# Attention steps of a macaron block: K, Q and V projected in one run ahead of the transposes, and the order of copies on ScalarE and VectorE

## The diff under test

In steps 2 to 28, TensorE projects K, Q and V in one run of nine matmuls, and the six groups of transposes follow. Before, it was K, group 0, Q, group 1, V, groups 2 to 5. In these steps VectorE writes the low halves of K and Q ahead of its copy of group 0, where they stood behind it. In steps 2 to 30 ScalarE copies z behind the high halves of K and Q; before, it did so only in steps 29 and 30. `has_v(g)` is true for g < 29.

```diff
 # ScalarE, step
-                z_last = G - 3 <= g < G - 1
+                z_last = 2 <= g < G - 1
                 if g >= 2 and not z_last:
                     evac_z(*before(b, p, 2))
...
 # VectorE, step
-                if g >= 2:
+                lows_first = g >= 2 and has_v(g)
+                if g >= 2 and not lows_first:
                     evac_pt(*before(b, p, 1), 0)
                 if g >= 1:
                     reciprocals(g, p % 2, 1)
                 if 1 < g < G - 1:
                     qk_low(g * 2 + 3, k_lo, k_hi, par, C_BK + nxt, K_BANK)
                     qk_low(g * 2 + 4, q_lo, q_hi, par, C_BQ + nxt, Q_BANK)
+                if lows_first:
+                    evac_pt(*before(b, p, 1), 0)
                 if g >= 1:
                     evac_pt(*before(b, p, 1), 2)
...
 # TensorE, step
+                if g > 1 and has_v(g):
+                    project_qk(nb, nxt, 0, Q_BANK)
+                    if p == 5:
+                        pe.wait_ge(xhi_ready, b + 2)
+                        pe.wait_ge(xlo_ready, b + 2)
+                    pe.wait_ge(misc_free, g)
+                    project_v(b + (p >= 5), v_place(g), MISC).then_inc(misc_full, 1)
                 if g >= 1:
                     pe.wait_ge(s_masked, g * CPP + 7)
                     transposes(*before(b, p, 1), 0)
-                if 1 < g < G - 1:
+                if 1 < g < G - 1 and not has_v(g):
                     project_qk(nb, nxt, 0, Q_BANK)
                 if g >= 1:
                     pe.wait_ge(s_masked, g * CPP + CPP)
...
                     transposes(*before(b, p, 1), 1)
-                if has_v(g):
-                    if p == 5:
-                        pe.wait_ge(xhi_ready, b + 2)
-                        pe.wait_ge(xlo_ready, b + 2)
+                if g < 2:
                     if g >= 1:
                         pe.wait_ge(misc_free, g)
                     project_v(b + (p >= 5), v_place(g), MISC).then_inc(misc_full, 1)
```

## What the kernel has to compute

```python
x = layernorm(layernorm(resid)) * ln_w + ln_b
q = einsum('bsd,hde->bshe', x, W_q) + b_q          # 16 heads of 64
k = einsum('bsd,hde->bshe', x, W_k) + b_k
v = einsum('bsd,hde->bshe', x, W_v) + b_v
scores = where(causal, einsum('bqhe,bkhe->bhqk', q, k) * 64 ** -0.5, -inf)
pattern = softmax(scores, axis=-1)
z = einsum('bhqk,bkhe->bqhe', pattern, v)
attn_out = einsum('bqhe,hed->bqd', z, W_o) + b_o
```

## The kernel as it stood

| what | value |
|---|---|
| median of 3 runs | 404.92 us (404.59 to 405.17) |
| the profiled execution's own time | 405.37 us |
| its span in the trace | 403.5 us |
| PE (TensorE matmul) busy | 395.2 us (98%) |
| PEld (weight load) busy | 304.4 us (75%) |
| DVE (VectorE) busy | 303.9 us (75%) |
| ACT (ScalarE) busy | 296.3 us (73%) |
| POOL (GpSimd) busy | 279.9 us (69%) |
| chain that ended last, by engine | PE 90%, DVE 6%, POOL 2% |

### One profiled run, no edit

The page is one execution under the profiler, slowest core; times in us unless marked ns, Lnnn a source line. Parts: engine busy times, 40 slices in busy tenths (PEclk is TensorE's granted clock), DMA queues, the critical chain, the costliest instruction groups (busy, mean ns, idle before and its releaser), DMA issues.

```text
span 403.5 us, 8254 instructions
## 1 busy us (share of the span) xinstructions
PE 395.2 (98%) x2795; PEld 304.4 (75%) x2795; DVE 303.9 (75%) x1027; ACT 296.3 (73%) x828; POOL 279.9 (69%) x368
## 2 busy tenths in 40 slices
PE   7999989999999999999999999999999999999997
PEld 6788867777777777777778777777777777668886
DVE  4879589989888569899973888788748998554432
ACT  2565699887788678788883889888848878844564
POOL 5266159898999848988985788878837879952000
PEclk9999999999999999999999999999999999999999
DMA  6991000000000000000000000000043000001521
GB/s 202 266 291 52 2 1 2 2 1 2 2 0 2 0 2 2 0 2 2 1 2 2 0 2 0 2 2 0 3 104 106 2 0 2 2 1 37 146 79 54
DMA packets 23171, 13.93 MB, mean 35 GB/s; under 512 B 7069, under 2 KB 20954, under 8 KB 23130
## 3 DMA queue, kind: packets, MB, share of 16 engines
q1 hardware_dynamic: 22832, 13.27, 12.0%
q10 hardware_dynamic: 298, 0.13, 0.1%
HBM read 12.35 MB, written 1.05 MB: 33 GB/s over the span
## 4 chain that ended last, share of the span: by engine, by line
PE 90%; DVE 6%; POOL 2%; issue 0%; ACT 0%; POOLq 0%; DVEq 0%; ACTq 0%
PE bank L1352 17%; PE bank L1336 16%; PE bank L1323 15%; PE bank L1178 7%; PE bank L1091 6%; PE bank L1189 6%; PE bank L1362 5%; PE bank L1092 5%; PE bank L1093 5%; DVE prob L972 3%; PE bank L1205 2%; PE bank L1461 1%; POOL prob L480 1%; PE bank L1164 1%; PE bank L1111 1%; PE bank L1216 1%
## 5 line engine op out<-in xcount | busy, mean ns | idle before, releaser
L480 POOL TENSOR_TENSOR prob<-prob,row_rec 128x384 f32<-128x384 f32 (+3 forms) x256 | 176.1, 721 | 48.2 <-DVE row_rec L979 48.0
L672 ACT ACTIVATE prob<-prob,neg_max 128x128 f32<-128x128 f32 (+3 forms) x256 | 140.2, 549 | 28.7 <-DVE neg_max L972 28.7
L972 DVE CUSTOM_DVE_ANT_0 prob<-bank,mask 128x128 f32<-128x128 f32 (+3 forms) x256 | 109.4, 483 | 26.2 <-PE bank L1323 25.7
L1336 PE MATMUL bank<-ident,prob 128*128 128x128 f32 x640 | 84.8, 273 | 0.4 <-POOL prob L480 0.4
L1336 PEld LDWEIGHTS bank<-ident,prob 128*128 128x128 f32 x640 | 75.0, 141 | 12.4 <-DVE neg_max L972 0.8
L1352 PE MATMUL bank<-probT,v_sb 128*64 128x256 f32 (+3 forms) x512 | 76.0, 439 | 0.0
L988 DVE COPY probT<-bank 128x512 f32<-128x512 f32 (+1 forms) x96 | 56.5, 596 | 21.6 <-PE bank L1336 18.9
L1352 PEld LDWEIGHTS bank<-probT,v_sb 128*64 128x64 f32 x512 | 33.9, 136 | 42.8 <-issue 38.2
L682 ACT COPY probT<-bank 128x512 f32<-128x512 f32 (+1 forms) x96 | 48.1, 512 | 13.2 <-PE bank L1336 11.1
L672 ACT ACTIVATION_READ_ACCUMULATOR prob<-prob,neg_max 128x1 f32 x256 | 47.9, 187 | 0.0
L1323 PE MATMUL bank<-k_hi,q_lo 64*128 64x128 f32 (+3 forms) x256 | 44.9, 345 | 1.0 <-DVE q_lo L902 1.0
(11 more groups left out here) (133 smaller groups left out, 663.3 us busy)
## 6 DMA issues: line engine op xcount, KB each, us to landing
w_sb<-in_L_ffn_w SPq DMA_DIRECT2D x32, 256.0 KB, 4.3
out_x<-x_res SPq DMA_DIRECT2D x7, 128.0 KB, 1.8
x_res<-in_L_attn_resid_stream SPq DMA_DIRECT2D x2, 256.0 KB, 4.7
probT<-in_L_attn_W_q SPq DMA_DIRECT2D x1, 512.0 KB, 7.0
probT<-in_L_attn_W_k SPq DMA_DIRECT2D x1, 512.0 KB, 8.9
probT<-in_L_attn_W_v SPq DMA_DIRECT2D x1, 512.0 KB, 7.0
wo<-in_L_attn_W_o SPq DMA_DIRECT2D x1, 512.0 KB, 6.9
bv_row<-in_L_attn_b_v SPq DMA_DIRECT2D x1, 512.0 KB, 6.3
```

What stands on the lines that cost most here:

```text
L480: pool.tensor_tensor(chunk, chunk, row_rec[:, p % 2, s:s + 1].broadcast_to([P, P * (qi + 1)]), ALU.mult).then_inc(prob_ready, 1)
L672: act.activation(chunk, chunk, ACT.Exp, bias=neg_max[:, p % 2, s:s + 1], scale=-1.0, accum_out=row_sum[:, p % 2, s:s + 1]).then_inc(exp_do ...
L972: dve.tensor_tensor_reduce(prob[:, p % 2, h, Q_AT[qi]:Q_AT[qi] + w], src, mask[:, S - w:S], -SCALE, BIG, ALU.add, ALU.min, neg_max[:, p % ...
L1336: ins = pe.transpose(bank[:, at + (qi - key) * P:at + (qi - key + 1) * P], prob[:, p % 2, h, Q_AT[qi] + key * P:Q_AT[qi] + (key + 1) * P], ...
```

## Expected

The prediction took TensorE to bound the attention steps, with a new wait of 0.35 us in each of 27 steps: 404.9 + 9.5 = 414.4 us, range 409 to 418.

## Measured

Slower: a run takes 2.8% more time than it did.

The changed kernel takes 416.0 us (415.78 to 416.25, 4 runs) beside 404.81 us before: ratio 1.028, 95% interval 1.0268 to 1.0293. That is 11.2 us slower.

A forecast was written before the change was run, and what follows sets the result against it.

The forecast's parts named there:

- TensorE sets the time and the change takes no work from it: Attention steps: only work taken from TensorE or a new wait moves the end; nine projection matmuls and twenty transposes stay.
- the way to the other side: TensorE: fewer switches between transposes and projections save about 0.05 us a step, copy in time, giving 403.5 us; chance 0.08 faster.
- an earlier operand from another engine gives nothing: Attention steps: TensorE waited for Q's low half only once, 0.5 us, over 60 to 330 us; all else is there early.
- the fifth group would wait 0.25 us and lose 0.1 more in restarting: Fifth transpose, each changed step: wants to start at 195.84, copy ends at 196.09; 0.25 us wait plus 0.1 restart, 0.35 together.
- the loss isn't absorbed but comes back from step to step: The cycle from scores through exponentials, highs, lows and copy to the next scores closes every step, so 0.35 us recurs.
- The sum: All 27 changed steps: 27 times 0.35 us is 9.5 us, added to 404.9 us, giving 414.4 us.
- the copy's place: VectorE's copy freeing the first bank, moved behind both low halves: starts at 195.41, takes 0.68 us, ends at 196.09.

## Afterwards

### Why the prediction was right

**The cause.** The change costs 11.2 us (404.8 to 416.0) because a new wait comes up in each of the 27 changed steps. VectorE's copy of the first transposed group out of PSUM now stands behind both low halves; the fifth group (group 4) is written to the same bank and waits for it. With the fifth group in another bank in 16 of the 27 steps the kernel took 409.5 us: the plain ones among them fell from 9.28 us to the 8.88 of before, and 11 waits were left, for the 11 steps not treated.

**That TensorE sets the time and the change takes no work from it: right.** With the wait for the bank removed, nine projections and twenty transposes took 4.47 us in the new order; interleaved they had taken 4.46. The gain that I gave as the way to the other side, fewer switches between projections and transposes, doesn't show here: the two totals differ by 0.01 us.

**That an earlier operand from another engine gives nothing: right but for one step.** The one wait for Q's low half that the trace of before shows from 60 to 330 us, 0.51 us in step 28, cost that step 0.64 us (9.52 where step 27 took 8.88). With the low halves first and the fifth group in another bank this step took 8.87.

**That the fifth group would wait 0.25 us and lose 0.1 more in restarting: right as a mechanism, with both sizes a little off.** In the trace of before the first tile of this group starts at 195.79, which is 8.13 us after the step's first scores (187.66); after the change it starts 8.47 us after them (201.07 - 192.60). So it waits 0.34. The forecast had placed the start at 195.84, 0.05 too late, and left out the 0.04 from the end of the copy to the start of the tiles; the end of the copy came where it was forecast. From the group's start to the next scores it was 0.75 before and 0.81 after, so the restart costs 0.06; no row stood behind the 0.1. Together that is 0.40 in a plain step where 0.35 was forecast.

**That the loss isn't absorbed but comes back from step to step: right in 25 of the 27.** The other two are steps 2 and 28, below. In a plain step the chain of waits closes a cycle through exponentials, K's high half, both low halves, the copy, the last six transposes and the next scores. With z's copy put back into that cycle, 0.47 us longer, the kernel took 428.7 us in one run, 12.7 more, which is 27 times 0.47.

**The sum.** 27 times 0.35 gave 9.5; 27 times 0.40 is 10.8. Three steps lost more, 0.90 to 0.92 us: those after a transpose of a new x, where ScalarE makes x's high half (0.51 us from start to start) ahead of K's. Step 3 lost 0.59, for a cause that stays open. Two lost less: step 28 nothing (9.52 and 9.51), as the new wait only took the place of the one for Q's low half, and step 2 0.15 us. None of this was in the sum. In the two traces steps 2 to 28 together take 11.9 us more; the spans differ by 10.5, as the stretch ahead of the attention steps was 1.2 us shorter in the second execution.

**What the forecast left out.** It blamed the copy's place. That is the wait which shows, but not all of the cause. With VectorE's copy put back in front of the low halves the kernel still took 414.4 us: the first group is ready only after nine projections, the copy then delays the low halves, and the scores wait instead. With TensorE's order of before and the two other changes kept it took 420.6 us: Q is projected later there, and Q's high half waits for it. So TensorE's order harms or helps by what the other engines do: it delays the copy where that comes first, and it brings Q 0.42 us forward where the low halves come first (the third matmul of Q starts 1.27 us after the first of K instead of 1.69). TensorE's order alone, with z's copy and the low halves as before, wasn't run.

**How it reads in the profile.** By the Trainium skill (Perfetto Trace Analysis, Identifying the Most-Contended Engine) the busy share of matmuls is no good measure of how close a kernel is to the roofline. The trace agrees: TensorE's busy time rose from 395.2 to 399.8 us with the same 2795 matmuls, and its share fell by only one point. The Trainium skill also says (Trainium Kernel Development and Optimization, Best Practices) that consistent bubbles can mean that SBUF or PSUM ran out. The trace agrees for one PSUM bank: there is one bubble in each of the 27 changed steps, at the same place, and it was gone in all 16 whose fifth group had another bank.

### What to carry to other kernels

Before moving a copy out of PSUM behind other work, find who writes that bank next and when it wants to start; the time between the two is all the slack there is. Here it was 1.5 us (the copy ended at 194.32, the next writer started at 195.79), and waiting for K's high half and writing two low halves moved the copy by 1.8 (it started 5.98 us after the step's first scores, and 7.74 after the change). An engine that is idle for a quarter of the time can still close a cycle that is longer than the work of the busiest one, so add up the cycle from consumer to consumer and not the busy shares. And where three engines are reordered together, price each part with the others in place: here TensorE's new order saved 4.6 us beside the two other changes (420.6 to 416.0), though with the copy ahead of the low halves the scores waited under it.

### What the runs showed of the hardware

The matmul row tells less than half of the lost time: in the step shown it has 0.19 us idle in front of the fifth group, as the modelled ends of the fourteen tiles before it run on. The weight load has the full wait, 0.42 us:

```profile
201.07 0.64 PEld L1339 LDWEIGHTS bank<-ident,prob 128*128 128x128 f32 x6 [0.42 <-DVE probT L988]
```

The step itself is 0.40 us longer. From 60 to 340 us the matmul rows show 6.8 us of this wait and the weight loads 13.1, where steps 2 to 28 took 11.9 us longer. So for a wait in front of TensorE the weight load's row, or the distance between starts, is the one to read.
